# Routed rows in units of 64: two experts in each tile of a mixture-of-experts stage

**Profile.** One profiled execution on the slowest core, in us unless ns is written; L12 is line 12 of the kernel. 1 busy time (PEld: TensorE's weight loads), 2 busy tenths in 40 slices (PEclk: granted clock), 3 DMA queues, 4 the chain that ended last, 5 costly groups with the idle time before them and its releaser, 6 DMA issues.

```text
span 690.0 us, 12335 instructions
## 1 busy us (share of the span) xinstructions
PE 624.3 (90%) x4306; PEld 530.0 (77%) x4309; DVE 525.8 (76%) x904; ACT 497.7 (72%) x1146; POOL 424.6 (62%) x260
## 2 busy tenths in 40 slices
PE   4889999999994688899999999888969999999983
PEld 2378999999993433799999999885747777777763
DVE  6698999999998899899999999868602644444357
ACT  2989999999985878999999999774523542222225
POOL 0027999999997103499999999942752133333312
PEclk9979999999997999999999999999979999999997
DMA  6022544545440000245554554270222233333263
GB/s 191 4 79 84 154 150 143 147 145 156 139 148 0 1 4 18 80 154 150 150 151 148 152 156 143 91 241 23 100 77 77 69 107 106 103 105 104 70 251 137
DMA packets 54502, 77.81 MB, mean 113 GB/s; under 512 B 8112, under 2 KB 34384, under 8 KB 54448
## 3 DMA queue, kind: packets, MB, share of 16 engines
q1 hardware_dynamic: 50656, 66.74, 31.4%
q0 software_dynamic: 3792, 10.36, 4.2%
HBM read 58.21 MB, written 18.87 MB: 112 GB/s over the span
## 4 chain that ended last, share of the span: by engine, by line
PE 69%; DVE 10%; POOL 9%; ACT 7%; issue 4%; DMA 2%; SPq 0%; ACTq 0%; DVEq 0%; POOLq 0%
PE both L1321 16%; PE both L1401 13%; PE bank L1350 12%; POOL arena L1123 6%; PE both L1323 5%; PE bank L1409 3%; PE bank L1410 3%; PE both L1227 3%; DVE arena L649 2%; PE bank L1342 2%; DVE st L415 2%; PE both L1241 2%; PE bank L1506 1%; POOL residual L1133 1%; DMA tok_a<-y_tok 1%
## 5 line engine op out<-in xcount | busy, mean ns | idle before, releaser
L1123 POOL TENSOR_TENSOR arena<-arena,rings 128x1024 f32<-128x1024 f32 x126 | 296.9, 2374 | 16.2 <-DVE arena L649 12.0
L1321 PE MATMUL both<-rings,tok_a 128*128 128x128 f32 x1280 | 181.7, 275 | 3.7 <-DVE arena L649 2.8
L1321 PEld LDWEIGHTS both<-rings,tok_a 128*128 128x128 f32 x1280 | 163.0, 192 | 5.4 <-issue 5.4
L649 DVE TENSOR_TENSOR_SCAN arena<-rings,both 128x1024 f32<-128x1024 f32 x64 | 145.0, 2279 | 11.9 <-PE both L1323 6.3
L649 DVE TENSOR_TENSOR_SCAN arena<-late,both 128x1024 f32<-128x1024 f32 x62 | 140.4, 2278 | 6.7 <-ACT late L994 2.6
L1350 PE MATMUL bank<-ident,arena 128*128 128x128 f32 x1024 | 133.0, 273 | 2.8 <-POOL arena L1123 1.4
L1350 PEld LDWEIGHTS bank<-ident,arena 128*128 128x128 f32 x1024 | 115.6, 141 | 4.3 <-POOL arena L1123 1.9
L1006 ACT ACTIVATE rings<-ident,b_tok 128x128 f32<-128x128 f32 x320 | 105.7, 387 | 0.3
L1166 POOL DMA_INDIRECT y_tok<-rings,dest x47 | 45.2, 962 | 88.0 <-DVE rings L802 87.7
L1006 ACT ACTIVATE rings<-tok_a,b_tok 128x256 f32<-128x256 f32 x192 | 88.8, 494 | 0.0
L1323 PE MATMUL both<-ident,rings 128*128 128x128 f32 x384 | 83.8, 273 | 0.0
(11 more groups left out here) (218 smaller groups left out, 968.6 us busy)
## 6 DMA issues: line engine op xcount, KB each, us to landing
rings<-c_rows SPq DMA_DIRECT2D x128, 256.0 KB, 3.3
w_sb<-w SPq DMA_DIRECT2D x18, 352.0 KB, 4.1
x_sorted<-zeros SPq DMA_DIRECT2D x47, 128.0 KB, 3.3
rings<-x_sorted SPq DMA_DIRECT2D x47, 128.0 KB
arena<-w SPq DMA_DIRECT2D x2, 2048.0 KB, 12.8
residual<-x SPq DMA_DIRECT2D x4, 512.0 KB, 5.8
tok_a<-y_tok SPq DMA_DIRECT2D x4, 512.0 KB, 7.0
w_sb<-y_tok SPq DMA_DIRECT2D x4, 512.0 KB, 7.6
```

Source lines behind the costliest of these rows:

```text
L649: dve.tensor_tensor_scan(h_s, decay_s.rearrange("p h t -> p (h t)"), both[s % B_RING][:, :], 0.0, ALU.mult, ALU.add).then_inc(h_ready, 1)
L1123: pool.tensor_tensor(h_both, h_both, c_row, ALU.mult).then_inc(hc_ready, 1)
L1321: pe.matmul(o, tok_a[:, c, h * P:(h + 1) * P], v_ring[:, s % V_RING, j, 0:P], start=True, stop=True)
```

**Starting point.**

| what | before |
|---|---|
| median of 3 runs (range) | 689.82 us (688.89 to 690.32) |
| the profiled execution: its own time, its span | 692.08 us, 690.0 us |
| TensorE (PE) busy | 624.3 us (90%) |
| VectorE (DVE) busy | 525.8 us (76%) |
| ScalarE (ACT) busy | 497.7 us (72%) |
| GpSimd (POOL) busy | 424.6 us (62%) |
| TensorE's share of the chain that ended last | 69% |
| granted TensorE clock, mean | 0.966 |

**Computes.**

```python
def _L1_ffn_ref(x, gate_w, w1, w2, w3, sw1, sw2, sw3):   # INTER = 176, N_EXPERTS = 16, TOP_K = 2
    def _swiglu(t, wa, wb, wo):
        h = jax.nn.silu(t @ wa.T) * (t @ wb.T)
        return h @ wo.T
    t = x.reshape(-1, DIM)                                # 2048 x 256, float32
    scores = jax.nn.softmax(t @ gate_w.T, axis=-1)
    weights, indices = jax.lax.top_k(scores, TOP_K)
    y = jnp.zeros_like(t)
    for e in range(N_EXPERTS):
        w_e = jnp.sum(jnp.where(indices == e, weights, 0.0), axis=-1)
        y = y + _swiglu(t, w1[e], w3[e], w2[e]) * w_e[:, None]
    z = _swiglu(t, sw1, sw3, sw2)
    return (y + z).reshape(shape)
```

**Modification.** Each expert's rows now begin at a multiple of 64, and a tile holds two units of 64 rows that may belong to two experts. The number of units is fixed at 64 + 15 = 79, that of tiles at 40. Each up and each down product is split in two with 64 stationary columns each, the first half of the rows with the first unit's expert (weights addressed by register as before), the second half with the second unit's expert; the two write partitions 0 to 63 and 64 to 127 of the same bank. The second expert's weights are copied for each tile to a place that alternates between two: the up weights (128 x 704) by VectorE, the down weights (128 x 512) by ScalarE, which read that expert's number into a register of their own. The table of the units' experts is computed with units on the partitions and turned by one more TensorE product. The additions to the residual rows that VectorE does during the loop are spread over 8 tiles in place of 4. The diff, cut to its core:

```diff
-TILES = 2 * T // P + E - 1
+UNIT = P // 2
+UNIT_BITS = 6
+UNITS = 2 * T // UNIT + E - 1
+TILES = (UNITS + 1) // 2
...
+            dve.tensor_scalar(unit_diag[:, :], ident[:, :], unit_expert[:, 0:1], None, ALU.mult).then_inc(units_in, 1)
...
+                dve.wait_ge(units_turned, 1)
+                for a in range(2):
+                    dve.tensor_scalar(half_e[a][:, :], expert_rows_out()[:, :, a], float(E - 1), None, ALU.min)\
+                       .then_inc(experts_ready, 1)
...
+            def stage_up(at, i):
+
+                if i == 0:
+                    dve.wait_ge(experts_ready, 2)
+                    dve.wait_ge(sorted_ready, 16 * 2 * C)
+                dve.reg_load(second_reg[i % LOADS], half_e[1][0:1, at.slice(i)])
+                e = dve.snap(second_reg[i % LOADS], min_val=0, max_val=E - 1)
+                dve.tensor_copy(staged_up[:, i % 2], w13_sb[:, :, bass.ds(e, 1), :]).then_inc(up_staged, 1)
...
                 if i + 2 < TILES:
                     tile_in(at, i + 2)
+                    stage_up(at, i + 2)
                 if at.m is None and i == 0:
                     softmax_sums()
-                elif at.m is None and 1 <= i <= Q:
-                    restore(i - 1)
+                elif at.m is None and 1 <= i <= C // 2:
+                    restore(2 * i - 2)
...
+            def stage_down(at, i):
+
+                if i == 0:
+                    act.wait_ge(experts_ready, 2)
+                    act.wait_ge(sorted_ready, 16 * 2 * C)
+                act.reg_load(second_reg[i % LOADS], half_e[1][0:1, at.slice(i)])
+                e = act.snap(second_reg[i % LOADS], min_val=0, max_val=E - 1)
+                act.activation(staged_down[:, i % 2], w2_both[:, :, bass.ds(e, 1), :], ACT.Copy).then_inc(down_staged, 1)
...
                     turned_out(i % 2).then_inc(tgT_copied, 1)
+                    stage_down(at, i)
...
-            def down(o, e, k, first, last):
-                pe.matmul(ysum[o][:, 0:D], gatedT[:, k, 0, :], w2a[:, e, :], start=first, stop=False)
-                return pe.matmul(ysum[o][:, 0:D], gatedT[:, k, 3, :], w2b[:, e, :], start=False, stop=last)
+            token_halves = [slice(0, UNIT), slice(UNIT, P)]
+
+            def up_halves(e, k):
+
+                for h in range(H):
+                    for t, w in zip(token_halves, (w13_sb[:, h, e, :], staged_up[:, k, h])):
+                        ins = pe.matmul(bank[k][t, 0:2 * INTER], tile_xT[:, k, h, t], w, start=h == 0, stop=h == H - 1)
+                return ins
+
+            def down_halves(e, k):
+
+                for a in range(2):
+                    for t, w in zip(token_halves, ((w2a, w2b)[a][:, e, :], staged_down[:, k, a])):
+                        ins = pe.matmul(ysum[k][t, 0:D], gatedT[:, k, 3 * a, t], w, start=a == 0, stop=a == 1)
+                return ins
...
                     pe.wait_ge(xt_copied, at(i + 2))
-                    up([tile_xT[:, (i + 1) % 2, h, :] for h in range(H)], bass.ds(expert(i + 1), 1), (i + 1) % 2).then_inc(tup_ready, 1)
+                    pe.wait_ge(up_staged, at(i + 2))
+                    up_halves(bass.ds(expert(i + 1), 1), (i + 1) % 2).then_inc(tup_ready, 1)
...
                 pe.wait_ge(tgT_copied, at(i + 1))
-                down(i % 2, bass.ds(expert(i), 1), i % 2, True, True).then_inc(ty_ready, 1)
+                pe.wait_ge(down_staged, at(i + 1))
+                down_halves(bass.ds(expert(i), 1), i % 2).then_inc(ty_ready, 1)
```

More of the change, by code:

```diff
@@ L95, in sandwich_kernel @@
         zeros = sb("zeros", [P, D])
-        counts_sb = sb("counts_sb", [P, 2 * E + TILES + E * C + P])
+        counts_sb = sb("counts_sb", [P, E + TILES + E * C + P])
         iota_e = counts_sb[:, 0:E]
[L98 to L101, removed]
+        iota_tile = counts_sb[:, E:E + TILES]
+        not_first = counts_sb[:, E + TILES:E + TILES + E * C]
+        iota_p = counts_sb[:, E + TILES + E * C:E + TILES + E * C + P]
         row_sb = sb("row_sb", [P, 3 + C])
@@ L118, in sandwich_kernel @@
         chunk_end = part(E, C)
-        more_rows = part(E, E)
-        past_end = part(TILES, E)
         slot = part(C, E)
@@ L135, in sandwich_kernel @@
         dest = sb("dest", [P, TILES], U32)
-        tiles_e, tile_end, row0 = (sb(n, [P, E]) for n in ("tiles_e", "tile_end", "row0"))
+        units_u = sb("units_u", [P, E], U32)
+        units_e, unit_end, unit0, past_end = (sb(n, [P, E]) for n in ("units_e", "unit_end", "unit0", "past_end"))
+        unit_expert, unit_diag = sb("unit_expert", [P, 1]), sb("unit_diag", [P, P])
         slot_f = sb("slot_f", [P, 2, C])
         slot_u = [sb(f"slot_u{k}", [P, C], U32) for k in range(2)]
-        tile_ef = sb("tile_ef", [P, TILES])
-        tile_e = sb("tile_e", [P, TILES], U32)
+        half_e = [sb(f"half_e{a}", [P, TILES], U32) for a in range(2)]
+        staged = tok_a.rearrange("p c d -> p (c d)")
+        staged_up = staged[:, 0:2 * H * 2 * INTER].rearrange("p (r h e i) -> p r h e i", r=2, h=H, e=1)
+        staged_down = staged[:, 4 * H * INTER:4 * H * INTER + 4 * D].rearrange("p (r k e d) -> p r k e d", r=2, k=2, e=1)
+        w2_both = arena[:, 0:2 * ES * D].rearrange("p (k e d) -> p k e d", k=2, e=ES)
         y_k = [tok_a, w13_sb[:, 0].rearrange("p e i -> p (e i)")[:, 0:C * D].rearrange("p (c d) -> p c d", c=C)]
@@ L225, in sandwich_kernel @@
             sem(n) for n in ("onehot_ready", "prefix_ready", "slots_ready", "experts_ready"))
+        units_in, units_turned = sem("units_in"), sem("units_turned")
+        up_staged, down_staged = sem("up_staged"), sem("down_staged")
         zeros_ready, sorted_zeroed, sorted_ready = sem("zeros_ready"), sem("sorted_zeroed"), sem("sorted_ready")
@@ L274, in sandwich_kernel, with expert_rows_out @@
         mix_part = [slice(0, CQ), slice(CQ, 2 * CQ), slice(2 * CQ, 3 * CQ), slice(3 * CQ, 3 * CQ + 2), slice(3 * CQ + 2, C)]
+        def expert_rows_out():
+            return work[0][:, C * E:C * E + 2 * TILES].rearrange("p (i a) -> p i a", a=2)
         def mix(c):
@@ L714, in _ @@
             settle()
-            done(dve.tensor_tensor(more_rows, chunk_end[:, :, C - 1:C].to_broadcast([P, E, E]),
-                                   iota_rows.unsqueeze(1).to_broadcast([P, E, E]), ALU.is_gt))
+            done(dve.tensor_scalar(units_u[:, :], chunk_end[:, :, C - 1], float(UNIT - 1), None, ALU.add))
             settle()
-            done(dve.tensor_reduce(tiles_e[:, :], more_rows, AX.X, ALU.add))
             done(dve.tensor_tensor(chunk_end, chunk_end, chunk_count.rearrange("p (e c) -> p e c", e=E), ALU.subtract))
+            done(dve.tensor_scalar(units_u[:, :], units_u[:, :], UNIT_BITS, None, ALU.logical_shift_right))
             settle()
-            done(dve.tensor_tensor_scan(tile_end[:, :], ones[:, 0:E], tiles_e[:, :], 0.0, ALU.mult, ALU.add))
+            done(dve.tensor_copy(units_e[:, :], units_u[:, :]))
             settle()
-            done(dve.tensor_tensor(row0[:, :], tile_end[:, :], tiles_e[:, :], ALU.subtract))
+            done(dve.tensor_tensor_scan(unit_end[:, :], ones[:, 0:E], units_e[:, :], 0.0, ALU.mult, ALU.add))
             settle()
-            done(dve.scalar_tensor_tensor(chunk_end, row0[:, :].unsqueeze(2).to_broadcast([P, E, C]), float(P), chunk_end,
+            done(dve.tensor_tensor(unit0[:, :], unit_end[:, :], units_e[:, :], ALU.subtract))
+            settle()
+            done(dve.scalar_tensor_tensor(chunk_end, unit0[:, :].unsqueeze(2).to_broadcast([P, E, C]), float(UNIT), chunk_end,
                                           ALU.mult, ALU.add))
@@ L739, in _ @@
                 dve.tensor_copy(slot_u[k][:, :], slot_f[:, k, :]).then_inc(slots_ready, 1)
-            done(dve.tensor_tensor(past_end, tile_end[:, :].unsqueeze(1).to_broadcast([P, TILES, E]),
-                                   iota_tile.unsqueeze(2).to_broadcast([P, TILES, E]), ALU.is_le))
+            done(dve.tensor_scalar(past_end[:, :], unit_end[:, :], row_sb[:, 0:1], None, ALU.is_le))
             settle()
-            done(dve.tensor_reduce(tile_ef[:, :], past_end, AX.X, ALU.add))
+            done(dve.tensor_reduce(unit_expert[:, :], past_end[:, :], AX.X, ALU.add))
             settle()
-            dve.tensor_scalar(tile_e[:, :], tile_ef[:, :], float(E - 1), None, ALU.min).then_inc(experts_ready, 1)
+            dve.tensor_scalar(unit_diag[:, :], ident[:, :], unit_expert[:, 0:1], None, ALU.mult).then_inc(units_in, 1)
             shared_gates(2)
@@ L791, in tile_in @@
                 dve.tensor_copy(tile_xT[:, i % 2].rearrange("p h t -> p (h t)"), work[i % 2][:, 0:D]).then_inc(xt_copied, 1)
+            second_reg = [dve.alloc_register(f"second{k}") for k in range(LOADS)]
+            def stage_up(at, i):
[5 more added lines that the diff above has]
+                dve.tensor_copy(staged_up[:, i % 2], w13_sb[:, :, bass.ds(e, 1), :]).then_inc(up_staged, 1)
             def tile_gate(at, i):
@@ L808, in tile_step, with restore @@
                     tile_in(at, i + 2)
```

(27 more changed lines are left out.)

**Forecast.** The prediction took TensorE to bound the loop over tiles: 40 tiles of 3.05 us (122 us) against 47 of 2.53 us (119 us), plus 3 us, and plus 6 us for alternating widths, gave 699 us, range 674 to 757.

**Outcome.** Change in run time: +0.79%.

| kernel | median | ratio to before, 95% interval |
|---|---|---|
| before | 689.77 us | |
| after | 694.63 us | 1.0079 [1.0057, 1.0102] |

The change costs 4.9 us. The profiled execution of after took 693.88 us, its span is 691.5 us. The first lines of its page: span, and then each engine's busy time, share and instructions.

What follows compares the result with a forecast made beforehand.

Steps and rivals of the forecast that it cites:

- TensorE's streaming sets the loop's time: Loop over routed tiles: TensorE busy for all of a 20 us stretch, VectorE for 8.23 us and ScalarE for 5.20 us.
- Seven tiles fewer, minus 17.7 us: Loop over routed tiles: seven of 47 tiles removed at 2.53 us each, 17.7 us, if a tile cost what it costs now.
- Halves overlap only in part, eight records in five slots, plus 0.52 us a tile: Up and down products on TensorE: split halves take five slots where four records took four, 0.52 us more for a tile.
- Alternating widths cost 0.16 us once a tile, 6 us in all: TensorE, where 64-column and full products alternate: some of an up record's 0.16 us beyond its slot may show, plus 6 us.
- The copies fit beside VectorE's work: Copies of the second expert's weights: at most 1.16 us of VectorE beside its 1.0 us a tile, so they fit.
- The rival, whole overlap and 672 us: Split products on TensorE: halves overlap entirely, nothing drains, 40 tiles of 2.53 us, 672 us; chance of any faster end 0.33.

**Why the prediction was right in sum and wrong in its terms.**

The main cause of the slower time: TensorE loses about 0.15 us at each passage between the 64-column halves and work on 128 stationary columns, and the change makes four such passages in every tile. A tile's period, the time from one tile's products to the next tile's, went from 2.49 to 3.09 us; 40 x 0.60 = 24 us outweigh the 17.4 us that seven dropped tiles give. With the same records ordered so that a tile has two passages, the period was 2.78 us and the kernel took 682.55 us, faster than before; with whole products in 40 tiles and everything else of the change kept, it was 2.49 us and 672.89 us; with the split alone in the 47 tiles of before, it was 3.09 us and 721.67 us. Periods of 2.49, 2.78 and 3.09 us for none, two and four passages lie on one line. The new order alone, in the kernel before, changed nothing (690.30 us, period 2.49 us). That the forecast of 699 us came close to 694.63 us is in part luck: two wrong terms nearly cancelled.

- **TensorE's streaming sets the loop's time: right.** It was busy for all of 20 us in the loop before and after, and the kernel's time followed its period in every run.
- **Seven tiles fewer, minus 17.7 us: right.** The prediction priced a tile by one period of 2.53 us; the mean over 42 tiles is 2.49, so it is 17.4 us. The kernel with 40 tiles and whole products took 17.6 us less than the kernel before.
- **Halves overlap only in part, eight records in five slots, plus 0.52 us a tile: wrong.** A float32 product appears as two records in the trace, and the prediction argued that only the second record of one half could run beside the first of the other. The trace shows the records of the two halves starting 0.01 us apart, eight in four slots. This term is zero.
- **Alternating widths cost 0.16 us once a tile, 6 us in all: the right place and size, counted wrongly.** The size of one passage was nearly right (0.15 us), but it is paid wherever the width changes, in both directions: four times a tile, 24 us in place of 6. Only one was counted because the prediction took it from an up record's hidden tail (the part of its 460 ns that the next record covers); whether a tail coming into view is the mechanism is not shown.
- **The copies fit beside VectorE's work: right, and cheaper than feared.** The bound was 1.16 us; the copy of 704 columns took 0.52 us on VectorE, and that of 512 columns 0.63 us on ScalarE. TensorE waited for neither within the steady loop (one wait of 0.3 us, for ScalarE's copy, at the last tile), and whole products with all the copies in place ran at the old period.
- **The sum.** Forecast: 40 tiles of 3.05 us, less 47 of 2.53 us, plus 6 us for the passages: 122 - 119 + 6 = plus 9 us, 699 us. Measured: 694.63 us. An overlap term of 21 us that does not exist (40 x 0.52) and 18 us of passages too few nearly cancel. Had the overlap been right and the passages counted as one, the forecast would have been 689.8 - 17.7 + 6 = 678 us, with the wrong sign.
- **The rival, whole overlap and 672 us, was right on the overlap.** Its second condition, that nothing is lost at a change of width, failed. The kernel whose 40 tiles have whole products, and so the old period, took 672.89 us.

The Trainium skill, TensorEngine Tiling (Array Packing), Key Properties, says that tiles of the array run matmuls and weight loads in parallel and that a change of tiling mode, unlike a change of tile, drains the engine. This case's traces agree: the halves start 0.01 us apart, and 0.15 us are lost at each passage but nothing between up and down halves of the same width. That the loss is a drain is not shown.

What stays open: whether the 0.15 us are the emptying of the array or the weight load that no longer runs ahead (it lasts 0.13 to 0.14 us and starts with its matmul at each passage). About 0.05 us, behind the passage, fits the load alone: a load that started only with its matmul put the next matmul 0.06 us late in the kernel before too, behind a wait and with no change of width. The 0.09 to 0.10 us ahead of the passage no run explains. And the sum over periods, plus 6.5 us, is 1.6 us more than the timed 4.9 us. The first up product starts at 534.0 to 535.3 us in the three traces with 40 tiles and at 536.5 to 538.0 us in the three with 47, which goes that way; what makes the routing ahead of the loop shorter was not tried.

**What to carry to other kernels.**

Here, halving the stationary columns to pack two products side by side cost no TensorE time in itself. Count the places where packed and full-width work meet, and multiply by the price of one (0.15 us here). Group packed work with packed work before judging the packing: the same instructions in another order turned 0.8% slower into 0.9% faster. When a loop is bound by one engine's stream, read its period and the starts inside it, not the busy shares: these stayed at 90% while the period grew by a quarter.

**What the runs showed of the hardware that was not expected.**

- Two float32 products of 64 columns in the two halves of the array ran wholly side by side: starts 0.00 to 0.01 us apart, and the eight records of an up group in four slots of about 0.30 us away from the passages, as the four records of the full products before.
- The weight loads of the halves also ran side by side, starting at most 0.01 us apart: 129 loads kept the load path busy for 8.50 us of 20, where the 96 loads of before took 14.89 us.
- A passage costs about 0.15 us in either direction, 0.09 to 0.10 us ahead of it and about 0.05 us behind it, and the next weight load does not run ahead across it.
- A transpose with 48 stationary columns beside ones with 128 cost nothing: two gate transposes took 0.22 us, as two of full width did.
- ScalarE's copy of 128 x 512 (0.63 us) took longer than VectorE's of 128 x 704 (0.52 us), both from SBUF to SBUF.
